# A table of scan counts per stage, the convolution's taps as matmuls, and tanh ahead of the decays

## What was changed

`schedule`'s passes are replaced by a table. `PLAN[stage]` is a number of duos ahead of the stage's tiles and the number at each tile (14 in a feed-forward stage, 8 in the others; the mixer stages have two more places behind their tiles). All engines take the duos from one running count. In chunks 1 to 3 the four taps of the convolution are four matmuls with diagonal matrices, which ScalarE makes once, and which are stored and streamed like other weights; ScalarE adds the bias. One product with C covers a whole duo, as does one copy of the carried state. `delta * u` goes from VectorE (one operation a chunk) to GpSimd (four, turn by turn), and the start of y into the mixer stage. The loads of B and C are issued by ScalarE. The squares for the RMS norm go to ScalarE. In a feed-forward stage ScalarE's tanh of a tile stands ahead of the decays of the duos at that tile.

```diff
-    ffn(1, 0, (None, None), None)
-    mamba(0, None, (1, 1))
-    ffn(1, 1, (None, (0, 0)), None)
-    mamba(1, (0, 1), (1, 2))
-    ffn(1, 2, ((0, 2), (0, 3)), ("g", 0))
-    out(0, (1, 0), ("m", 2))
-    mamba(2, (1, 1), (2, 0))
-    ffn(2, 0, ((1, 2), (1, 3)), ("g", 1))
-    out(1, (2, 0), (1, 3))
-    ffn(1, 3, ((2, 1), (2, 2)), None)
-    mamba(3, None, (2, 1))
-    ffn(2, 1, ((2, 3), (3, 0)), ("g", 2))
-    out(2, (3, 1), None)
-    ffn(2, 2, ((3, 2), (3, 3)), ("g", 3))
+PLAN = {
+    (1, 1): (0, [0, 1, 1, 1, 1, 1, 1, 1, 1, 1, 1, 1, 1, 1]),
+    ("m", 1): (1, [2, 1, 1, 1, 1, 1, 1, 1], [1, 1]),
+    (1, 2): (1, [1, 1, 1, 1, 1, 1, 1, 1, 1, 1, 1, 1, 0, 0]),
+    ("g", 0): (1, [0, 1, 1, 1, 1, 1, 0, 0]),
+    ("m", 2): (1, [2, 1, 1, 1, 1, 1, 1, 1], [1, 1]),
+    (2, 0): (1, [1, 1, 1, 1, 1, 1, 1, 1, 1, 1, 1, 1, 1, 0]),
+    ("g", 1): (1, [0, 1, 1, 1, 1, 1, 0, 0]),
+    (1, 3): (2, [1, 1, 1, 1, 1, 1, 1, 1, 1, 1, 1, 1, 1, 1]),
+    ("m", 3): (1, [1, 0, 1, 0, 1, 0, 0, 0], [0, 0]),
+    (2, 1): (0, [0, 1, 1, 1, 1, 1, 1, 1, 1, 1, 1, 1, 1, 1]),
+    ("g", 2): (1, [0, 1, 1, 1, 1, 1, 0, 0]),
+    (2, 2): (1, [1, 1, 1, 1, 1, 1, 1, 1, 1, 1, 1, 1, 0, 0]),
+}
...
-        st = [ps(f"st{s}", [P, QN, T]) for s in range(2)]
+        st = ctx.enter_context(nc.psum_tensor("st", [P, 2, QN, T], F32))
...
 GpSimd
+            def delta_u(c, jj):
+                g.wait_ge(mx_s, DT * c + 2 * jj + 2)
+                g.wait_ge(yi_s, DT * c + 2 * jj + 2)
+                u = u2[:, c % 2, 2 * jj:2 * jj + 2, :]
+                nc.gpsimd.tensor_tensor(u, u, delta2[:, c % 2, 2 * jj:2 * jj + 2, :], ALU.mult).then_inc(du_s, 1)
...
 ScalarE, mixer stage of chunks 1 to 3
+                    def conv_out(j):
+                        act.wait_ge(used_s, base("m", c) + TAPPED.index(("taps", j)) + 1)
+                        nc.scalar.activation(gu[j % 2][:, 1, :], gu[j % 2][:, 0, :], ACT.Identity, bias=convb_sb[:, j:j + 1]).then_inc(cb_s, 1)
+                        act.wait_ge(cb_s, DT * (c - 1) + j + 1)
+                        nc.scalar.activation(u2[:, c % 2, j, :], gu[j % 2][:, 1, :], ACT.Tanh, scale=0.5).then_inc(ct_s, 1)
...
+                    for j in range(DT + 1):
+                        if j < DT:
+                            conv_in(j)
+                            duos(tiles[j])
+                        if j == NORM_AT + 2:
+                            normed(nxt)
+                        if j:
+                            conv_out(j - 1)
+                        if j >= 3:
+                            y_init(j - 3)
...
 VectorE
+            def times_c(d):
...
+                nc.vector.tensor_tensor(zbuf[:, h, :, :, :].rearrange("p n s t -> p s n t"), st[:, :, :, :],
+                                        bcr[:, p % 2, 1, QN * h:QN * h + QN, :].unsqueeze(1).to_broadcast([P, 2, QN, T]),
+                                        ALU.mult).then_inc(z_s, 1)
...
+                def half(n):
+                    parts(min(3 * tiles[n], 1))
+                    a_part(n // 2, n % 2)
+                    parts(min(3 * tiles[n], 1))
+                    h_part(n // 2, n % 2)
+                    parts(max(3 * tiles[n] - 2, 0))
...
 TensorE, mixer stage of chunks 1 to 3
+                            for k in range(K):
+                                ins = nc.tensor.matmul(gu[j % 2][:, 0, :], w[:, k * P:(k + 1) * P], ur[:, j % 2, k:k + T], start=(k == 0), stop=(k == K - 1))
+                            ins.then_inc(used_s, 1)
+                            if j >= 2:
+                                project(j - 2)
```

More of the change, by code:

```diff
@@ L80 @@
[L80 to L90, removed]
@@ L92 @@
-CROSSED = [(c, PASSES - 1) for c in range(NC - 1)]
-EARLY = [n for n in PREPARED if n and n[0] == "g"]
+PER_PASS = 2 * TURNS
+PER_CHUNK = PASSES * PER_PASS
+DUOS = NC * PER_CHUNK
+STAGES = [(1, 0), ("m", 0), (1, 1), ("m", 1), (1, 2), ("g", 0), ("m", 2), (2, 0), ("g", 1), (1, 3), ("m", 3), (2, 1), ("g", 2), (2, 2), ("g", 3), (2, 3)]
+NEXT = {("m", 0): (1, 1), ("m", 1): (1, 2), (1, 2): ("g", 0), ("m", 2): (2, 0), (2, 0): ("g", 1), ("g", 1): (1, 3), ("m", 3): (2, 1), (2, 1): ("g", 2), (2, 2): ("g", 3)}
@@ new lines @@
+PREPARED = list(NEXT.values())
+EARLY = [n for n in PREPARED if n[0] == "g"]
+TAIL = {b: a[1] for a, b in zip(STAGES, STAGES[1:]) if a[0] == "m"}
+PLAN = {
[12 rows of a table added]
+}
+for stage in STAGES:
+    PLAN.setdefault(stage, (0, [0] * (IT if stage[0] in (1, 2) else DT)) + (([0, 0],) if stage[0] == "m" else ()))
+STARTS = {}
+for stage in STAGES:
+    STARTS[stage] = sum(PLAN[b][0] + sum(sum(part) for part in PLAN[b][1:]) for b in STAGES[:STAGES.index(stage)])
+assert STARTS[STAGES[-2]] == DUOS
+NORM_AT = DT - 3
@@ new lines, with place @@
+OPENS = {stage: "head" if STARTS[stage] == PER_CHUNK * c else "tiles" for stage, c in TAIL.items()}
+for stage in STAGES:
+    if stage[0] == "g":
+        assert STARTS[stage] >= PER_CHUNK * (stage[1] + 1)
+    if OPENS.get(stage) == "tiles":
+        assert STARTS[stage] + PLAN[stage][0] + sum(PLAN[stage][1][:TURNS]) <= PER_CHUNK * TAIL[stage]
+    if OPENS.get(stage) == "head":
+        assert PLAN[stage][0] == 0 and PLAN[stage][1][0] == 0
+def place(d):
+    c, q = divmod(d, PER_CHUNK)
+    p, q = divmod(q, PER_PASS)
+    return c, p, q // 2, q % 2
@@ L97, in behind @@
+def schedule(ffn, mamba, out):
+    for stage in STAGES:
+        if stage[0] == "m":
+            mamba(stage[1], NEXT.get(stage))
+        elif stage[0] == "g":
+            out(stage[1], NEXT.get(stage))
+        else:
+            ffn(stage[0], stage[1], NEXT.get(stage))
 def behind(stage):
@@ L112, in updates, with by_pe, mamba_slices @@
     return TT * (UPDATES.index((kind, c)) + 1)
+TAPPED = [("in", 0)] + [w for j in range(1, DT) for w in (("in", j), ("taps", j - 1))] + [("taps", DT - 1)]
+def by_pe(c):
+    return c > 0
+def mamba_slices(c):
+    return TAPPED if by_pe(c) else [("in", j) for j in range(DT)]
 def slices(stage):
-    return DT if stage[0] == "m" else 2 * DT
+    return len(mamba_slices(stage[1])) if stage[0] == "m" else 2 * DT
 def base(kind, c):
@@ L277, in load_slices @@
             def load_slices(stage, lo, hi):
[L279 to L284, removed]
+                before = base(*stage)
+                for n in range(lo, hi):
+                    if before + n >= STREAM:
+                        sp.wait_ge(used_s, before + n - STREAM + 1)
+                    if stage[0] == "m":
+                        what, j = mamba_slices(stage[1])[n]
+                        if what == "taps" and j == 0:
+                            sp.wait_ge(diagst_s, 32)
+                        src = wstream[j] if what == "in" else diag_dram[j]
+                    else:
+                        src = wstream[DT + n]
+                    sp.dma_start(stream[:, n % STREAM, :], src).then_inc(wst_s[n % STREAM], 16)
             def load_stream(stage):
@@ L291, in load_stream, with ffn @@
                     load_slices(behind[0], 0, STREAM)
[L293 to L307, removed]
+            def ffn(layer, c, nxt):
                 if layer == 2:
@@ L343, in _ @@
                 load_x(c)
+            for i in range(2):
+                sp.wait_ge(diag_s, TURNS * (i + 1))
+                sp.dma_start(diag_dram[TURNS * i:TURNS * (i + 1)].rearrange("j p e -> p j e"), diag[i]).then_inc(diagst_s, 16)
             schedule(ffn, mamba, out)
@@ L357, in norm_rstd @@
             def norm_rstd(stage):
[L358 to L370, removed]
+                m = STAGES.index(stage)
+                g.wait_ge(var_s, TT * (m + 1))
+                nc.gpsimd.tensor_tensor(rstd, var, neghalf[:, 0:TT], ALU.pow).then_inc(rstd_s, 1)
+                g.wait_ge(rstd_s, m + 1)
+                nc.gpsimd.tensor_tensor(shift, negmean, rstd, ALU.mult).then_inc(shift_s, 1)
@@ L406, in turn @@
[L406 to L420, removed]
@@ new lines, in weigh_up_to, with duos @@
+            def weigh_up_to(d):
+                while weighed[0] < min(d, PER_CHUNK * opened[0]):
+                    weigh()
+            def duos(n):
+                for _ in range(n):
+                    weigh_up_to(summed[0] + 3)
+                    add_up()
+            def delta_u(c, jj):
+                g.wait_ge(mx_s, DT * c + 2 * jj + 2)
+                g.wait_ge(yi_s, DT * c + 2 * jj + 2)
+                u = u2[:, c % 2, 2 * jj:2 * jj + 2, :]
+                nc.gpsimd.tensor_tensor(u, u, delta2[:, c % 2, 2 * jj:2 * jj + 2, :], ALU.mult).then_inc(du_s, 1)
@@ L444, in ffn @@
+            def ffn(layer, c, nxt):
+                stage = layer, c
+                before, tiles = PLAN[stage]
+                if stage not in PREPARED:
+                    norm_rstd(stage)
+                if stage == STAGES[0]:
                     up_low(0, 0)
@@ L447, in ffn @@
                         up_low(i, 0)
-                prepare(nxt)
-                run_pass(passes[0])
-                run_pass(passes[1])
+                if OPENS.get(stage) == "head":
+                    opened[0] += 1
```

(168 more changed lines are left out.)

567 lines of the change are left out of this document (223 added, 344 removed).

## The computation

```python
x = x + 0.5 * ffn(layernorm(x))
x = x + mixer(layernorm(x))
x = x + 0.5 * ffn(layernorm(x))

def ffn(x):                       # gate, up: 1792 x 512; down: 512 x 1792; int4 with scales
    return (silu(x @ Wg.T) * (x @ Wu.T)) @ Wd.T

def mixer(x):                     # D = 1024 channels, N = 16 states, K = 4 taps
    u, gate = split(x @ W_in.T)
    u = silu(causal_depthwise_conv(u, conv_w) + conv_b)
    dt, B, C = split(u @ Wx.T)    # 32, 16, 16; each RMS-normed with a weight
    delta = softplus(rmsnorm(dt) @ Wdt.T + dt_bias)
    state = exp(delta * A) * state + (delta * u) * B       # over time, per channel and state
    y = sum_n(state * C) + u * D
    return (y * silu(gate)) @ W_out.T
```

## Where the time went without the edit

| what | value |
|---|---|
| median of 3 runs | 1033.77 us |
| profiled execution, its own time | 1035.52 us |
| its span in the profile | 1033.8 us |
| mean granted clock of TensorE | 0.866 |
| busy: PE, DVE, ACT, POOL | 798.0, 785.5, 404.6, 666.9 us |

### Profiler output for the unedited kernel

The page is one execution under the profiler, slowest core; times in us unless marked ns, Lnnn a source line. Parts: engine busy times, 40 slices in busy tenths (PEclk is TensorE's granted clock), DMA queues, the critical chain, the costliest instruction groups (busy, mean ns, idle before and its releaser), DMA issues.

```text
span 1033.8 us, 12731 instructions
## 1 busy us (share of the span) xinstructions
PE 798.0 (77%) x4104; PEld 553.4 (54%) x4104; DVE 785.5 (76%) x1550; ACT 404.6 (39%) x979; POOL 666.9 (65%) x466
## 2 busy tenths in 40 slices
PE   3897799663498866627995969947989768989798
PEld 2665667352365543415663546626656535656565
DVE  6762717959999789898996999847899899982212
ACT  3222524344455433536543444325644334531100
POOL 2210106947599979558998989961779999990000
PEclk9998789976599978765998989968799898999899
DMA  9982210110101123101003321002110331004000
GB/s 307 330 265 87 87 66 2 41 61 21 42 1 42 51 74 121 62 21 42 9 34 102 113 72 42 1 0 83 42 42 1 123 105 38 2 1 142 1 1 21
DMA packets 40866, 69.63 MB, mean 67 GB/s; under 512 B 4032, under 2 KB 18624, under 8 KB 40800
## 3 DMA queue, kind: packets, MB, share of 16 engines
q1 hardware_dynamic: 40800, 68.82, 21.0%
HBM read 66.58 MB, written 2.23 MB: 67 GB/s over the span
## 4 chain that ended last, share of the span: by engine, by line
POOL 27%; PE 20%; DVE 13%; issue 12%; ACT 3%; DVEq 0%; POOLq 0%; ACTq 0%
POOL scanbuf L371 9%; POOL y L387 8%; POOL scanbuf L380 8%; PE gu L1093 6%; DVE st L748 6%; PE acc L1107 4%; PE gu L1195 3%; PE acc L1164 2%; PE gu L1066 2%; DVE u L935 2%; DVE scanbuf L763 1%; DVE hT_f L928 1%; PE acc L1201 1%; ACT dA L525 1%; PE acc L1183 1%
## 5 line engine op out<-in xcount | busy, mean ns | idle before, releaser
L371 POOL TENSOR_TENSOR scanbuf<-u,scanbuf 128x1024 f32<-128x1024 f32 x128 | 302.8, 2366 | 120.9 <-DVE st L748 76.4
L525 ACT ACTIVATE dA<-delta,a_sb 128x256 f32<-128x256 f32 x512 | 217.1, 468 | 114.1 <-DVE st L748 114.0
L1107 PE MATMUL acc<-wd,hT_f 128*128 128x512 f32 x448 | 221.2, 621 | 27.3 <-DVE hT_f L849 27.3
L748 DVE TENSOR_TENSOR_SCAN st<-dA,carry,scanbuf 128x256 f32<-128x256 f32 x256 | 176.8, 738 | 19.9 <-POOL scanbuf L371 7.7
L1093 PE MATMUL gu<-xT_f,wg 128*128 128x256 f16 x1344 | 177.9, 286 | 17.0 <-POOL wu L455 7.1
L1093 PEld LDWEIGHTS gu<-xT_f,wg 128*128 128x128 f16 x1344 | 136.5, 102 | 94.4 <-issue 70.2
L748 DVE TENSOR_TENSOR_SCAN st<-dA,scanbuf 128x256 f32<-128x256 f32 x256 | 161.4, 680 | 22.0 <-POOL y L387 7.1
L1093 PE MATMUL gu<-xT_f,wu 128*128 128x256 f16 x1344 | 175.0, 283 | 0.0
L387 POOL TENSOR_TENSOR y<-y,scanbuf 128x512 f32<-128x512 f32 x128 | 166.7, 1302 | 11.1
L763 DVE TENSOR_TENSOR scanbuf<-st,scanbuf 128x512 f32<-128x512 f32 x256 | 168.5, 676 | 1.1
L380 POOL TENSOR_TENSOR scanbuf<-scanbuf 128x512 f32<-128x512 f32 x128 | 163.6, 1278 | 1.0 <-DVE scanbuf L763 1.0
(11 more groups left out here) (76 smaller groups left out, 672.9 us busy)
## 6 DMA issues: line engine op xcount, KB each, us to landing
stream<-in_wstream SPq DMA_DIRECT2D x96, 256.0 KB, 2.6
scanbuf<-bc_scratch SPq DMA_DIRECT2D x32, 512.0 KB, 4.6
scanbuf<-in_gate_q SPq DMA_DIRECT2D x6, 512.0 KB, 5.7
scanbuf<-in_gate_s SPq DMA_DIRECT2D x6, 512.0 KB, 6.9
scanbuf<-in_up_q SPq DMA_DIRECT2D x6, 512.0 KB, 7.1
scanbuf<-in_up_s SPq DMA_DIRECT2D x6, 512.0 KB, 8.7
y<-in_down_q SPq DMA_DIRECT2D x12, 256.0 KB, 4.1
y<-in_down_s SPq DMA_DIRECT2D x12, 256.0 KB, 5.2
```

What stands on the lines that cost most here:

```text
L371: nc.gpsimd.tensor_tensor(wbuf[:, 2 * h:2 * h + 2, :, :], u2[:, c % 2, bass.ds(2 * jj, 2), :].unsqueeze(2).to_broadcast([P, 2, QN, T]), bc ...
L525: ins = nc.scalar.activation(dA[k % 2][:, i, :], tile(delta2[:, c % 2, :, :], j), ACT.Exp, scale=a_sb[:, p, bass.ds(j, 1), a:a + 1].rearra ...
L748: ins = nc.vector.tensor_tensor_scan(st[k % 2][:, i, :], dA[k % 2][:, i, :], wbuf[:, k, i, :], init, ALU.mult, ALU.add)
L1107: ins = nc.tensor.matmul(acc[tt][:, :], hT[:, s, tt * P:(tt + 1) * P], tile(wd, it * 2 + s), start=starts, stop=ends)
```

## Forecast, written ahead of the run

It took GpSimd to bound stages with many duos, with room elsewhere. First scans -5, two mixer stages even, 17 moved duos some -55, tighter starts -5, products and waits +11: net -54 us, to 980 us, range 955 to 1008.

## Timing with the edit

The kernel now needs 1.5% less time.

The changed kernel took 1019.08 us (median of 4 runs, 1018.75 to 1019.26) beside 1034.31 us for the kernel before on the same chip: a ratio of 0.9853, 95% interval 0.9835 to 0.9870. That is 15 us faster where 54 were forecast, and outside the range of 955 to 1008 us.

A forecast was written before the change was run, and what follows sets the result against it.

The forecast's parts named there:

- The failed step: Four feed-forward and three output stages: taking 17 duos out, 84 us at 4.95 each, lets some 55 us through.
- tighter order at stage starts: At the starts of stages: a term of -5 us, that is 5 us of gain.
- GpSimd sets the pace wherever a stage has many duos: Stages with many duos: GpSimd's three operations, 4.95 us a duo, 633 us for 128, bound them; busy 83.5 of 90.0 us.
- The two mixer stages that went from 8 to 12 duos: Two mixer stages: they come out even with four more duos each, as taps leaving VectorE free about 40 us.
- The 42 us for the taps on TensorE: Mixer stages: 96 tap matmuls of the form that takes 0.44 us add at most 42 us to TensorE.
- The first scanning stage: First feed-forward stage with scans: scans start some 15 us earlier, partly paid back by five more duos; net -5 us.
- room for the taps: Third mixer stage: TensorE, busy 34.8 of 63.0 us, can take the tap matmuls, at most 42 us.
- The 11 us forecast for new products and longer waits: GpSimd's products with delta and longer waits in the mixer chain: a cost of +11 us in the sum.
- The way to slower that was named: Mixer's chain through ScalarE and TensorE holds tiles 3 us more, one PSUM tensor serialises scans: 1045 us; slower 0.05.

## Looking back

### Why the prediction was wrong

The kernel became 15 us faster, 1019.08 us; 980 were forecast. The direction was right. The largest term of the sum failed, one had the wrong sign, and two came out by luck. A duo is one half of a scan turn: 4.9 us of GpSimd's time beside 4 decays on ScalarE and 4 scans on VectorE.

- Main cause of the gain: the taps on TensorE make room in the mixer stages, and the table uses it. With the taps put back on VectorE and ScalarE the kernel takes 1087.66 us, 66 more. With the taps on TensorE but the old numbers of duos it takes 1043.52 us, 2.2% (22 us) more. Neither half alone beats the kernel before.
- Main cause of the small size: the rest of the change costs about as much as it brings. With the old numbers of duos the changed kernel is 0.7% slower than the kernel before. In that run the first two mixer stages that hold duos are 27.6 us shorter, but the three feed-forward stages behind mixer stages are 29.4 us longer, and the last mixer stage 9.6. A part of the 29.4 may belong to that run alone, as it leaves the place for scans at the end of the mixer stages empty.
- The failed step: 17 duos out of crowded stages should have let 55 of their 84 us through, from stages that otherwise keep their length. Against the kernel before, those seven stages gave 17.6 us (22.0 with the feed-forward stage between them that keeps its 16 duos). The share per duo was not far off: within the new kernel the 17 duos gave 45.7 us, 3.2 of 4.9 each in the feed-forward stages and 1.8 in the output stages. What the forecast left out is that the feed-forward stages behind mixer stages lose their head start, and its term for "tighter order at stage starts", 5 us of gain, had the wrong sign. The kernel before computes the first decays of such a stage ahead of the softplus; the changed one computes them behind it, and VectorE waits 5.8 and 6.0 us for them in the first two of these stages (10.3 with the old numbers). GpSimd waits with it: in the first of them it was idle for 3.0 of 81.2 us before, for 8.5 of 83.3 in the changed kernel, and for 12.6 of 93.1 with the old numbers. Moving one duo's decays ahead again shortened the two stages by 2.5 and 2.2 us and the kernel by 5.5. That is the part which is shown. VectorE also makes scans before the feed-forward tile that TensorE waits for; that is read from the trace and was not tried alone, and what else the 29.4 us hold stays open.
- "GpSimd sets the pace wherever a stage has many duos" fits the trace at 16 duos a stage (busy for 82.1 of 85.9 us in the last full stage before) and in the tile loops of the mixer stages with 12 duos after (30.5 of 31.0 us), but hardly holds in feed-forward stages of 13. With a quarter of GpSimd's duo left out, 163 us in all, the kernel lost only 20 us. Some 17 us of GpSimd's work went from each feed-forward stage of 13 or 14 duos, and they lost 3.7, 2.4, 1.5 and 0.2 us, the last with GpSimd busy for 43.8 of 79.4. In the last one the order on ScalarE counts: with the decays ahead of the tanh the stage takes 76.4 us and the kernel 4.7 less. The changed kernel has VectorE scan before it touches the tile, which the kernel before did not; putting that back was not tried.
- The two mixer stages that went from 8 to 12 duos were forecast to take as long as before; they gave 5.6 and 4.9 us. The taps left VectorE with 40.6 us, as forecast, but the silu behind them went from 29.3 to 13.2 us, as one of its operands now lies in PSUM; that was not in the sum.
- The 42 us for the taps on TensorE, measured 46.1, were luck. The forecast took 96 matmuls at 0.44 us. The trace has two records for each, 192, and 0.44 us is the length of a record while records overlap: the group it was taken from is busy for 70.6 us in 256 records, 0.28 us each.
- The first scanning stage should have gained 5 us, five duos included. It became 4.1 us longer, and the stages ahead of it 2.8. GpSimd's first weighting did start 21 us earlier, at 141.8 instead of 162.6 us, but 13 duos need 64 of the 66 us from there to the end of the stage. With 8 duos the stage takes 74.2 us, beside 75.0 before: the scans then end early, and their earlier start is worth only 0.9 us.
- The last mixer stage: its four duos are free (50.7 us with them, 50.2 without), but the stage is 10.0 us longer than before, because TensorE sets its pace. The forecast saw room for the taps where TensorE was busy for 34.8 of 63.0 us. That is the average of a stage with scans: in the tile loop of the last mixer stage TensorE was busy for 18.1 of 18.2 us already before, and with 1.7 us of taps per tile, 13.8 us in all, it is busy for 26.6 of 26.6. Taps on VectorE again in this stage alone don't mend it, as four duos are laid there: it then takes 58.5 us. The 11 us forecast for new products and longer waits covered this by size, not by cause: the products, moved back to VectorE, were worth 4.3 us.
- The way to slower that was named, 3 us more per mixer tile with the relief lost, did not come: even in the last mixer stage it is some 1.3 us a tile (10.0 us for 8). Whether the one PSUM tensor for the scans costs anything was not tried.

### What to carry to other kernels

Taking work out of a crowded stage pays only down to the next bound, and that bound is often the head of the stage: look at what each engine still has to do there before the engine that matters can start. Before giving work to an engine because its average leaves room, look at the loop that the work goes into: where no scans filled the mixer's loop, TensorE had no room in it. When a change redraws the order of every engine, time it once with the old distribution of the work; that one run splits the gain of the distribution from the cost of the rest, if the places are the old ones too. When the list of waits turns round (114 us of ScalarE's waits for VectorE became 62 of VectorE's for ScalarE), don't take its total for what it costs: turned back, it was worth 4.7 us. The few long waits at the starts of two stages, of which only a part could be undone, were worth more, 5.5 us.

### What the runs showed of the hardware

- VectorE's operations with two operands in SBUF lengthen beside GpSimd's weighting. A pair of taps takes 0.85 us alone, and 2.95 us when it meets a weighting, which takes 2.50 instead of 2.35; it is the second tap of the pair that lengthens, to 2.57 us, and it ends 0.28 us after the weighting. A silu pair with both operands in SBUF took 2.89 us in the kernel before; its row is

```profile
225.62 2.89 DVE L935 SCALAR_TENSOR_TENSOR u<-u,tbuf 128x256 f32<-128x256 f32 x2
```

  With one operand in PSUM, as after the change, it takes 0.42 us each, and the scans, whose decays lie in PSUM, keep their 0.68 and 0.74 us in all of these kernels. The Trainium skill, page "SBUF — State Buffer", section "SBUF: two separate sides", calls the pair of ports between VectorE and GpSimd "an **exclusive lock**, not a bandwidth split", taken by VectorE operations with two SBUF inputs. The trace agrees in what it slows and what not.
- The product with delta takes 1.14 us a piece on VectorE on average and 1.27 on GpSimd. Moving it takes 20 us off GpSimd and puts 18 on VectorE, as the half of the products that meet GpSimd's work take 1.58 us and the others 0.69.
- A switch between the softplus and the exponentials costs ScalarE 1.28 us each way, and both switches lie on the path at the start of a stage behind a mixer stage. The Trainium skill, page "ScalarE: Activation LUTs", section "What ACT_TABLE_LOAD costs", has 1283 ns for the load, which the rows match. It counts 2.66 us for a whole switch, with some 1380 ns of drain; here the first operation behind the load starts 1.29 us after the load's own start (286.12 and 287.41 us), and the load starts as soon as the operation ahead of it has ended, so 1.3 us is what a switch costs in these kernels.
